# Grouped attention: one maximum over three PSUM banks of scores in place of one for each bank

### What does this kernel compute?

```python
q = (hidden_states @ Wq).reshape(B, S, N_HEADS, HEAD_DIM)
k = (encoder_hidden_states @ Wk).reshape(B, S_enc, N_KV_HEADS, HEAD_DIM)
v = (encoder_hidden_states @ Wv).reshape(B, S_enc, N_KV_HEADS, HEAD_DIM)
q = rms_norm(q, q_norm_w)
k = rms_norm(k, k_norm_w)
k = jnp.repeat(k, groups, axis=2)
v = jnp.repeat(v, groups, axis=2)
scores = jnp.einsum('bqhd,bkhd->bhqk', q, k) * scale
probs = jax.nn.softmax(scores, axis=-1)
out = jnp.einsum('bhqk,bkhd->bqhd', probs, v)
out = out.reshape(B, S, N_HEADS * HEAD_DIM)
return out @ Wo
```

### Which lines change?

One instruction reads the 1444 scores of the three banks as one row and writes the maximum of the head; the tile and the semaphore of the partial maxima are gone. DVE waits for the third bank's products before it.

```diff
-        mx, top, nb = sb("mx", [S, 2, NS]), sb("top", [S, 2]), sb("nb", [S, 2])
+        top, nb = sb("top", [S, 2]), sb("nb", [S, 2])
...
                 def maximum(h, b):
-                    for g in range(NS):
-                        dve.wait_ge(s_done, (b * H2 + h) * NS + g + 1)
-                        nc.vector.tensor_reduce(mx[:, h % 2, g:g + 1], k.psum[0:S, SC + g, 0:min(BANK, M - g * BANK)],
-                                                AX.X, ALU.max).then_inc(mx_ready, 1)
-                    dve.wait_ge(mx_ready, (b * H2 + h + 1) * NS)
-                    nc.vector.tensor_reduce(top[:, h % 2:h % 2 + 1], mx[:, h % 2, :], AX.X, ALU.max).then_inc(top_ready, 1)
+                    dve.wait_ge(s_done, (b * H2 + h + 1) * NS)
+                    nc.vector.tensor_reduce(top[:, h % 2:h % 2 + 1], k.psum[0:S, SC:SC + NS, :].rearrange("p g n -> p (g n)")[:, 0:M],
+                                            AX.X, ALU.max).then_inc(top_ready, 1)
                     dve.wait_ge(top_ready, b * H2 + h + 1)
                     nc.vector.tensor_scalar(nb[:, h % 2:h % 2 + 1], top[:, h % 2:h % 2 + 1], gw.neg[0:S, 0:1], P_GROW,
                                             ALU.mult, ALU.add).then_inc(nb_ready, 1)
```

More of the change, by code:

```diff
@@ L1598, in grouped_attention @@
             sem(n) for n in ("a", "vp", "vh", "v", "sq", "ssq", "ln", "rn", "nn", "ta", "hi", "tar"))
-        s_done, mx_ready, top_ready, nb_ready, e_ready, rs_ready, t_done, ph_ready, pt_ready, o_done, ot_ready, y_done, x_step = (
-            sem(n) for n in ("s", "mx", "top", "nb", "e", "rs", "t", "ph", "pt", "o", "ot", "y", "xs"))
+        s_done, top_ready, nb_ready, e_ready, rs_ready, t_done, ph_ready, pt_ready, o_done, ot_ready, y_done, x_step = (
+            sem(n) for n in ("s", "top", "nb", "e", "rs", "t", "ph", "pt", "o", "ot", "y", "xs"))
         def turned_item(j):
```

### What did one profiled run look like?

The page is one execution under the profiler, slowest core; times in us unless marked ns, Lnnn a source line. Parts: engine busy times, 40 slices in busy tenths (PEclk is TensorE's granted clock), DMA queues, the critical chain, the costliest instruction groups (busy, mean ns, idle before and its releaser), DMA issues. The chain is left out here.

```text
span 681.0 us, 13051 instructions; the slowest of 8 cores (665.3 to 681.0 us)
## 1 busy us (share of the span) xinstructions
PE 610.5 (90%) x5151; PEld 446.4 (66%) x5151; DVE 415.8 (61%) x999; ACT 348.5 (51%) x698; POOL 56.1 (8%) x77
## 2 busy tenths in 40 slices
PE   5699999999994999789989999998999989995995
PEld 3345555556993679745567777654687779994684
DVE  5666556553441454569788887897788865333325
ACT  2888887885221222357566555675556532221230
POOL 3000000000230003300000000000000002750000
PEclk9799999999997899979999999999999999997899
DMA  8500000000167024760000000000000001557000
GB/s 237 185 1 2 2 3 1 2 3 19 50 228 232 38 70 141 238 240 1 1 1 1 1 1 1 1 0 1 1 1 1 1 1 55 178 164 227 7 1 12
DMA packets 17318, 40.05 MB, mean 59 GB/s; under 512 B 1922, under 2 KB 12038, under 8 KB 17002
## 3 DMA queue, kind: packets, MB, share of 16 engines
q1 hardware_dynamic: 17258, 39.22, 17.9%
HBM read 39.01 MB, written 0.20 MB: 58 GB/s over the span
## 5 line engine op out<-in xcount | busy, mean ns | idle before, releaser
L600 ACT ACTIVATE a_pr<-psum 128x800 f32<-128x800 f32 (+1 forms) x96 | 80.2, 837 | 11.0 <-PE psum L508 4.3
L866 PE MATMUL psum<-XT,W 128*128 128x200 f32 x448 | 84.8, 334 | 0.0
L932 POOL TENSOR_TENSOR m_h<-m_hu,m_WB 128x200 f32<-128x200 f32 x56 | 37.0, 664 | 559.4 <-ACT m_WB L919 516.2
L1802 ACT ACTIVATE g_pt<-psum 128x500 f16<-128x500 f32 (+1 forms) x96 | 44.4, 499 | 66.0 <-PE psum L1699 66.0
L1630 PE MATMUL psum<-g_Wkv,ctx_parts 128*128 128x512 f16 (+1 forms) x288 | 70.9, 389 | 5.4 <-PEq L817 5.4
L1689 PE MATMUL psum<-g_KT,g_QT 128*100 128x512 f16 (+1 forms) x288 | 64.6, 369 | 12.3 <-ACT g_pr L1791 11.7
L866 PEld LDWEIGHTS psum<-XT,W 128*128 128x128 f32 x448 | 75.4, 190 | 0.1
L1895 DVE TENSOR_TENSOR g_pt<-psum,g_pt 128x500 f16<-128x500 f32 (+1 forms) x96 | 51.7, 568 | 17.2 <-ACT g_pt L1802 17.1
L1883 DVE TENSOR_REDUCE g_mx<-psum 100x1 f32<-100x512 f32 (+1 forms) x96 | 58.4, 654 | 5.3 <-PE psum L1689 4.6
L1689 PEld LDWEIGHTS psum<-g_KT,g_QT 128*100 128x100 f16 x288 | 33.9, 124 | 38.2 <-ACT g_pr L1791 16.9
L906 ACT ACTIVATE m_th<-psum 128x200 f32<-128x200 f32 x56 | 18.9, 337 | 70.1 <-PE psum L866 70.1
(11 more groups left out here) (276 smaller groups left out, 948.8 us busy)
## 6 DMA issues: line engine op xcount, KB each, us to landing
W<-in_L_W SPq DMA_DIRECT2D x28, 768.0 KB, 5.4
c_values<-in_ctx SPq DMA_DIRECT2D x4, 1280.0 KB
h_ctxT<-in_ctxT SPq DMA_DIRECT2D x2, 1444.0 KB, 12.6
g_Wq<-in_L_Wq SPq DMA_DIRECT2D x1, 2048.0 KB, 12.2
g_Wo<-in_L_Wo SPq DMA_DIRECT2D x1, 2048.0 KB, 18.9
c_values<-in_ctx SPq DMA_DIRECT2D x8, 82.0 KB
h_Wkv<-in_L_WkvT SPq DMA_DIRECT2D x1, 512.0 KB, 11.9
g_raw<-in_L_Wk SPq DMA_DIRECT2D x1, 512.0 KB, 4.1
```

What stands on the lines that cost most here:

```text
L600: nc.scalar.activation(pr[0:m, n % 2, r, :, :], k.psum[0:m, bank:bank + 2, 0:4 * S], ACT.Exp).then_inc(exp_done, 1)
L866: last = nc.tensor.matmul(k.psum[:, at + c % BUF, 0:T], weights.gate_up(first + c, n, w), k.XT[:, w, :], start=(w == 0), stop=(w == DC - 1))
```

### How long did it take before?

| what | value |
| --- | --- |
| time, median of 3 runs | 681.68 us (681.54 to 682.42) |
| span of the profiled execution | 681.0 us (the cores: 665.3 to 681.0) |
| PE busy | 610.5 us (90%) |
| DVE busy | 415.8 us (61%) |
| ACT busy | 348.5 us (51%) |
| maxima of the banks, L1883, 96 of them | 58.4 us, 654 ns each |
| exps, L1791, 32 of them | 49.9 us, 1559 ns each; ACT idle before them 7.2 us, for the bias |
| score products, L1689, 288 of them | 64.6 us; PE idle before them 12.3 us, mostly for the exp |

### Faster or slower?

Change in run time: +2.3%.

The changed kernel took 699.55 us (median of 5 runs, 697.39 to 701.51), against 682.42 us for the kernel before in the 5 runs beside it. The ratio is 1.0229, with a 95% interval of 1.0202 to 1.0256: on 681.68 us that is 15.6 us (13.8 to 17.5) slower. Forecast were 698.5 us, from 694.0 to 702.5.

The account below looks back on a forecast made before the run. The loop of PE scores, DVE maximum and bias, and ACT exp was taken to bound the heads, going from 5.22 to 5.79 us. 13.7 us for steady heads and 3.3 us for first heads made 17 us: 698.5 us, range 694.0 to 702.5.

Parts of the forecast that it names:

- the maxima before hid behind the score products: Steady heads before the change: first maximum 0.85 us after PE's start, bias ready at 3.13 us, 0.2 to 0.3 us to spare.
- The length of the new maximum: DVE's single maximum over 1444 elements, after the last bank: 1.66 to 1.75 us, between slopes of 1.04 and 1.14 ns.
- the exp's start: ACT's exp in steady heads: 2.08 + 1.68 + 0.32 = 4.08 us after PE's start instead of 3.41 to 3.51.
- the 1.71 us from there to the next scores: Steady loop, from ACT's exp start to PE's next scores: 1.71 us, giving a loop of 5.79 us against 5.22.
- 24 heads: Steady heads of the loop: 0.57 us added for each of 24, 13.7 us.
- The first four heads of each batch: Heads where DVE and ACT also split the values: they lose less, about 0.4 us each, 3.3 us.
- DVE's saved time: DVE's busy time falls by some 0.4 us a head, which buys nothing, as DVE then waits for the last bank.
- a maximum of about 1.0 us in one stream: DVE reading three banks at about 1.0 us or less: bias no later than now, 681 us; rows spoke against it.
- The rivals: Experiments' other explanations: multi-bank instruction slow by itself; later start or DVE's order holds PE up; PE's gaps lower its clock.

### Why was the prediction right?

The main cause: the maximum over a head's 1444 scores lies on the loop PE scores, DVE maximum and bias, ACT exp, PE scores. Before, two of its three parts ran while PE was still writing the other banks. As one instruction, it starts when PE has written the last bank, 2.07 us after PE's first score product instead of 0.85, and its whole 1.66 us come after that. The exp starts at 4.02 us instead of 3.41 to 3.51, and the heads are 5.71 us apart instead of 5.22. From the first exp to the last the time grew from 210.7 to 224.7 us, 14.0 of the 15.6 us measured (13.8 to 17.5); the first head's exp, 4.01 us after its first product instead of 3.22, adds 0.8, and what is left of 0.8 us is within the uncertainty. Two more placements agree: with the first two banks in one maximum, begun before the last product, and the third in another the heads were 5.43 us apart, and with three short maxima all behind it 6.03 us. The mean spans of single cores with like granted clocks (0.965 to 0.985) grew in step: by 7.7 us with the first two banks in one, by 15.0 us with the single maximum, and by 24.7 us with three late maxima.

Point by point:

- The forecast said that the maxima before hid behind the score products and that the bias had only 0.2 to 0.3 us to spare. This held for the steady heads: with a late maximum of 932 elements, 1.13 us long, the bias came at 3.41 instead of 3.13 us, the exp started at 3.45 to 3.50 us, and the spacing stayed at 5.21 to 5.24 us; with 1.66 us it rose to 5.71. In the first head of a batch the bias had no time to spare: ACT waited for it before the change too.
- The length of the new maximum was put at 1.66 to 1.75 us, with 1.68 in the sum; it took 1.662 us, at 1.04 ns an element (1129 ns for 932 elements, 1662 for 1444). The lower slope was the right one; that of 1.14, taken from instructions of 512 and 420 elements that ran back to back, was too steep. Of the exp's start, forecast at 4.08 us, 4.02 was measured, and of the 1.71 us from there to the next scores, 1.69. So 0.50 us was added for each steady head and not 0.57.
- That was multiplied by 24 heads, the last twelve of each batch: 13.7 us. Measured over the same heads are 12.1 us (per batch 5.51 us over the last eleven spacings and 0.56 us over the one before them). This term was 1.6 us too large, nearly all by its rate.
- The first four heads of each batch were put at 0.4 us each, 3.3 us in all, without rows beside it. Measured are 0.79 us for the first exp's start and 0.42 us over the next three spacings, 1.2 us a batch, 2.4 us in all or 0.3 us a head: this term was 0.9 us too large, and as no row stood behind it, it is luck that its size came out near.
- The step from one batch to the next grew by 0.2 us beyond its first head, a term that the forecast did not have. The sum of all is 14.8 us where 17 were forecast, and 15.6 us were measured. So the mechanism was right and its sizes were a little high; that the whole time still fell within about 1 us of the forecast owes something to the 0.8 us that the parts do not account for.
- DVE's saved time was said to buy nothing. It fell by 11.3 us, 0.35 a head, and DVE's wait for the last product took up 35.1 us.
- What would have saved the time, a maximum of about 1.0 us in one stream, did not come: 1444 elements took 1.66 us.

The rivals fell. With the three short maxima kept but all made to wait for the third bank, the spacing was 6.03 us and the least time 707.4 us, against 5.71 us and 697.4 us with the single maximum, so that the short form by itself does not bring the speed back. With a late maximum over only 420 elements, the wait for the last product and DVE's order being those of the changed kernel, the spacing was 5.21 us and the time 0.9997 (0.9948 to 1.0045) of that before, so that neither the late start nor the order costs. And PE's granted clock was 1.00 in the attention of layer 2 in every core of the two profiled executions, before and after, so that the clock is not where the 16 us went.

The Trainium skill, page "Perfetto Trace Analysis", section "Optimizing Scalar/DVE Operations", states both halves of this case: grouping into larger operations helps "if the engine is saturated", and "If Scalar/Vector aren't saturated, but are causing bubbles on other engines, breaking up instructions may allow work to be completed sooner." The trace agrees with the second: DVE was busy for 61% of the span, and one larger instruction in place of four added 11 us to PE's idle time before the score products. No run here has a saturated DVE, so the first is not tested. The three late maxima show the limit of the second: broken up, but started only after the last product, they made the kernel slower still.

### What carries over to other kernels?

Where an engine consumes what another writes piece by piece, count not its busy time but what is left of it once the last piece is written. Here three small maxima had 0.58 us and a small one left, and one large one 1.66 us; only if that rest fits under another wait (here ACT's copies, up to 3.4 to 3.5 us after the start) is fusing free, and then it saves DVE's time (here some 0.35 us a head). A change of one size, here 420, 932 and 1444 elements behind the last product, finds that threshold directly.

### What did the runs show of the hardware?

- A maximum over 32-bit scores in PSUM goes through bank borders in one instruction without added time: 420 elements in one bank took 596 ns, 932 and 1024 over two banks 1129 and 1224, and 1444 over three 1662, all on one line with a slope of 1.04 ns and about 0.16 us fixed. Three in a row, all of them late (686 + 686 + 585 = 1957 ns), cover 1.79 us, so that two neighbours overlap by some 0.08 us. The Trainium skill, page "VectorE: DVE Perf Modes", section "The TRN2 errata — SBUF-src ops pay a fixed extra latency per instruction", states (N + 151) / 0.96 ns for the add of two 32-bit tensors. Carried over to this reduction, which is another instruction, that is an estimate of 1661.5 ns for N = 1444, and the 1662 measured agree with it.
- The heads became regular: before, the first four spacings were 5.63, 5.25, 5.84 and 5.15 us, as DVE also splits values there; after, every one of them is 5.71 or 5.72 us. The longer wait for the last product swallowed DVE's other work: in the second head of the first batch DVE still stood idle for 0.31 us before its maximum.
- Cores with a low mean granted clock took longer, and in most of the cores traced the low clock lay ahead of this stage. In the kernel with 420 elements late one core was granted 0.81 from 250 to 300 us and 0.78 from 300 to 332 (mean 0.936, span 693.6 us), and another 0.97 and 1.00 there (mean 0.979, span 668.7 us); from the first exp to the last both took 208.6 us. In four traced cores, two of the kernel with 1024 and then 420 elements and two of that with 932, a granted clock of 0.81, a mean that lies between the levels of 1.2 and 2.4 GHz, reached through the first batch of this stage. In the kernel with 1024 and then 420 elements (the profile by stretches, core 0, then core 3):

```profile
332.00:400.00 68.00, 66.52 (x402) 46.16 (x402) 47.00 (x93) 35.19 (x64) 0.00 (x0) 0.81 0.00 1
...
332.00:400.00 68.00, 61.55 (x489) 47.51 (x488) 52.51 (x109) 39.26 (x71) 0.00 (x0) 1.00 0.00 1
```

  At 0.81 PE is busy for 66.5 of 68 us and sets the pace, with spacings of 5.72 and 6.35 us in turn, where the core at 1.00 has 5.43. Why those cores had that clock stays open. It was as low on entry: in the kernel with 932 elements such a core was granted 0.84 from 200 to 300 us and 0.81 from 300 to 332, before the changed instructions.
